# A two-stage kernel: another order of the work within a step, and the first expert block begun before the attention's end

### Which function is being tuned?

```
xn = layernorm(x)
q = elu(xn @ Wq.T + bq) + 1;  k = elu(xn @ Wk.T + bk) + 1;  v = xn @ Wv.T + bv
kv = einsum('bthd,bthe->bhde', k, v)                     # sums over the sequence, by head
den = einsum('bthd,bhd->bth', q, k.sum(axis=1))
attn = (einsum('bthd,bhde->bthe', q, kv) / clip(den, 1e-6))  @ Wo.T + bo
probs = softmax(xn @ Wg);  topw, topi = top_k(probs, 2);  topw = topw / sum(topw)
combine = sum(one_hot(topi) * topw)
y_e = relu(xn @ W1[e]) @ W2[e]                           # for 8 experts, 256 -> 512 -> 256
out = x + attn + sum_e combine_e * y_e
```

### What does the change do?

- The order of the pieces within a step changes on ScalarE (the high parts of the turned queries and rows ahead of the keys' and queries' parts) and on VectorE (the queries' low parts and the adds ahead of the rest, the routing pieces later). VectorE's steps after the 64th get a loop of their own, in which `tables` comes at step 65 in place of 68; on TensorE the `sums` of these steps come first.
- The bias row of the output projection, a product of 2 contracted rows and 256 columns for each tile, is a product of 128 contracted rows (all but two hold zeros) and 512 columns for each pair of tiles.
- The PSUM tiles `ps_g` and `ps_kq` change places, so that the first expert block's `ps_x` and `ps_h` lie in the banks of `ps_t` and `ps_g`.
- The loads of the first two expert blocks are issued at step 82 in place of 93. TensorE transposes the first block's rows at step 90, among the output projections, and does its first layer with no wait for the last adds; those waits stand after it, before the second block's transposes. VectorE makes that block's low parts at steps 89 and 91; ScalarE waits for the last products of the attention before it writes `hts`.

The diff, cut to its core:

```diff
         wvs = sb(c, "wvs", [P, HALVES, C])
         wos = sb(c, "wos", [P, HALVES, C])
         bv_c = sb(c, "bv_c", [P, HALVES])
-        bo_both = sb(c, "bo_both", [2, C], F32R)
-        ones_two = sb(c, "ones_two", [2, P], F32R)
+        bo_both = sb(c, "bo_both", [P, C], F32R)
+        ones_all = sb(c, "ones_all", [P, P], F32R)
         head_mask = sb(c, "head_mask", [P, P])
         kqf = sb(c, "kqf", [P, KRING + QRING * TILES, C])
...
 
-        ps_t, ps_kq, ps_g, ps_o, ps_m = psums(
-            ("ps_t", [P, HALVES, GT]), ("ps_kq", [P, 2, GT]), ("ps_g", [P, HALVES, GT]),
+        ps_t, ps_g, ps_kq, ps_o, ps_m = psums(
+            ("ps_t", [P, HALVES, GT]), ("ps_g", [P, HALVES, GT]), ("ps_kq", [P, 2, GT]),
             ("ps_o", [P, 2, C]), ("ps_m", [P, GT]))
         ps_x, ps_h, ps_y = psums(
             ("ps_x", [P, 2, HALVES, BLOCK]), ("ps_h", [P, 2, FU, 2, BLOCK]), ("ps_y", [P, 2, SUB, C]))
...
             return None
+
+        LAST_GROUP = NT + TILES * (GROUPS - 1)
+        FIRST_LOADS, FIRST_TURN = LAST_GROUP + LAST[WEIGH], LAST_GROUP + LAST[REST] + 1
 
         def unit(x):
...
-            LAST_LOAD = NT + TILES * (GROUPS - 1) + LAST[ADD] - 2
-
             for at in range(SLOTS):
-                if at == LAST_LOAD + 1:
+                if at == FIRST_LOADS:
                     a_ended(sp)
                     sp.wait_ge(table_ready, 4)
...
+            nc.scalar.copy(bo_both[0:2, :], bo_raw[:, :]).then_inc(bo_hi, 1)
             normalize(1, range(TILES))
 
             for at in range(SLOTS):
                 n, t = at // TILES, at % TILES
                 s, v = sequence_end(at)
                 w, u = unit(at)
-                if at < TT:
-                    key_parts(at)
-                    copy_logits(at)
-                    query_parts_of(at)
-                    exponential(at)
                 if s is not None and v == 2:
                     copy_sums(s)
                 if s is not None and v == 4:
                     copy_turned(s)
                 if s is not None and v == 8:
                     leading_m(s)
+                if w is not None and u == (1 if w < UNITS - 1 else 0):
+                    gate_exp(w)
                 g = attention(at, LEAD)
                 if g is not None:
                     leading_q(g)
-                if w is not None and u == (1 if w < UNITS - 1 else 0):
-                    gate_exp(w)
                 if at < TT:
                     if t == 1 and n + 1 < GROUPS:
                         leading_xn(n + 1)
+                    key_parts(at)
+                    copy_logits(at)
+                    query_parts_of(at)
+                    exponential(at)
                     if at % 2 == 0 and at // 2 < CHUNKS:
                         leading_ffn(at // 2)
                     if t > 1 and n + 2 < GROUPS:
@@ -691,7 +693,6 @@
 
             act.wait_ge(table_ready, 4)
             a_ended(act)
-            attention_ended(act)
 
             def leading_xg(b, k):
...
                         leading_w1(b + 1, (k + 1) % STEP, p + (k + 1) // STEP, 0)
+                    if first:
+                        act.wait_ge(o_ready, 2 * GROUPS)
                     leading_h(b, k, 0)
                     if more:
...
                 s, v = sequence_end(at)
                 w, u = unit(at)
                 last_unit = w == UNITS - 1
-                if 0 <= at - 1 < TT:
+                if at >= TT:
+                    continue
+                g = attention(at, REST)
+                if g is not None:
+                    rest_of_q(g)
+                g = attention(at, ADD)
+                if g is not None:
+                    add_attention(g, 0)
+                g = attention(at, ADD, 1)
+                if g is not None:
+                    add_attention(g, 1)
+                if at > 0:
                     key_query(at - 1)
+                if s is not None and v == 2:
+                    copy_sums(s)
+                if s is not None and v == 6:
+                    mask_kv(s)
+                if t == 2 and n + 1 < GROUPS:
+                    rest_of_xn(n + 1)
+                if s is not None and v == 8:
+                    rest_of_m(s)
                 if w is not None and u == 0:
                     top_half(w, 1)
                     pick(w)
-                if s is not None and v == 8:
-                    rest_of_m(s)
-                if w is not None and u == (0 if last_unit else 1):
+                if w is not None and u == 1:
                     weights(w)
-                if w is not None and u == (1 if last_unit else 2):
+                if w is not None and u == 2:
                     slots(w)
-                if s is not None and v == 2:
-                    copy_sums(s)
+                if t == 2 and n + 3 < GROUPS:
+                    tile_stats(n + 3, range(TILES))
+                    tile_moments(n + 3)
+                if at % 2 == 1 and at // 2 < CHUNKS:
+                    rest_of_ffn(at // 2)
+                if at % UT == 5:
+                    top_half(at // UT, 0)
+                g = attention(at, WEIGH)
+                if g is not None:
+                    weigh(g)
+                g = attention(at, SCALE)
+                if g is not None:
+                    invert(g)
+                    scale(g)
+
+            def rest_of_xg(b, k):
+                dve.wait_ge(xg_hi, b + 1)
+                nc.vector.tensor_tensor(xgs[:, k % 2, LO], ps_x[:, k % 2], xgs[:, k % 2, HI].bitcast(F32), ALU.subtract
+                                        ).then_inc(xg_split, 1)
+
+            def rest_of_w1(b, k, u):
+                dve.wait_ge(w1_hi, FU * b + u + 1)
+                nc.vector.tensor_tensor(w1b[:, k % 2, u, :, LO], w1raw[:, k % 2, :, u * BLOCK:(u + 1) * BLOCK],
+                                        w1b[:, k % 2, u, :, HI].bitcast(F32), ALU.subtract).then_inc(w1_split, 1)
+
+            for at in range(TT, SLOTS):
+                s, v = sequence_end(at)
+                last, past = UNITS - 1, at - TT
+                if past == 0:
+                    key_query(TT - 1)
+                    top_half(last, 1)
+                    pick(last)
+                    weights(last)
+                if past == 1:
+                    slots(last)
+                if v == 6 and s == B - 1:
+                    mask_kv(s)
                 g = attention(at, REST)
                 if g is not None:
                     rest_of_q(g)
-                if at < TT and t == 2 and n + 1 < GROUPS:
-                    rest_of_xn(n + 1)
+                if past == 2:
+                    copy_sums(B - 1)
                 g = attention(at, ADD)
                 if g is not None:
                     add_attention(g, 0)
-                g = attention(at, SCALE) if at >= TT else None
+                g = attention(at, SCALE)
                 if g is not None:
                     invert(g)
                     scale(g)
                 g = attention(at, ADD, 1)
                 if g is not None:
                     add_attention(g, 1)
-                if s is not None and v == 6:
-                    mask_kv(s)
-                if at < TT:
-                    if t == 2 and n + 3 < GROUPS:
-                        tile_stats(n + 3, range(TILES))
-                        tile_moments(n + 3)
-                    if at % 2 == 1 and at // 2 < CHUNKS:
-                        rest_of_ffn(at // 2)
-                if at < TT and at % UT == 5:
-                    top_half(at // UT, 0)
+                if past == 1:
+                    tables()
+                if v == 11 and s == B - 1:
+                    rest_of_m(s)
                 g = attention(at, WEIGH)
                 if g is not None:
                     weigh(g)
-                g = attention(at, SCALE) if at < TT else None
-                if g is not None:
-                    invert(g)
-                    scale(g)
-                if at == TT + 4:
-                    tables()
+                if at == FIRST_TURN - 1:
+                    for u in range(FU):
+                        rest_of_w1(0, 0, u)
+                if at == FIRST_TURN + 1:
+                    rest_of_xg(0, 0)
 
             dve.wait_ge(table_ready, 4)
             attention_ended(dve)
...
                 else:
                     pe.wait_ge(o_added, 2 * g)
                 bank, parts = out_bank(g, pair), query_parts(g)
+                nc.tensor.matmul(bank, ones_all[:, :], bo_both[:, :].unsqueeze(1).to_broadcast([P, 2, C]), start=True, stop=False)
                 for a_ in range(2):
-                    nc.tensor.matmul(bank[:, a_], ones_two[:, :], bo_both[:, :], start=True, stop=False)
                     cols = slice((2 * pair + a_) * P, (2 * pair + a_ + 1) * P)
                     for h in range(HALVES):
                         ins = product(bank[:, a_], lambda j: parts[:, j, h, cols], lambda j: ms[:, g // GB % 2, j, h],
-                                      False, h == HALVES - 1)
```

(44 more changed lines are left out.)

### What does the profiler show before the change?

The page is one execution under the profiler, slowest core; times in us unless marked ns, Lnnn a source line. Parts: engine busy times, 40 slices in busy tenths (PEclk is TensorE's granted clock), DMA queues, the critical chain, the costliest instruction groups (busy, mean ns, idle before and its releaser), DMA issues.

```text
span 833.7 us, 19312 instructions
## 1 busy us (share of the span) xinstructions
PE 746.8 (90%) x5580; PEld 708.5 (85%) x5581; DVE 516.3 (62%) x1273; ACT 446.6 (54%) x1048; POOL 425.0 (51%) x388
## 2 busy tenths in 40 slices
PE   5897796978877985897999999999999999999992
PEld 4787786877777874777999999999999999999992
DVE  5675977767667568765556555565555656556550
ACT  5997865455554421114555555655556555565550
POOL 5257773627277547000555546555464554645544
PEclk9999989899989987698999999999999999999996
DMA  6245553424334324256777777777777677777753
GB/s 189 79 133 150 162 172 110 163 76 134 124 130 156 110 94 159 77 187 194 168 183 162 187 168 165 181 162 182 174 169 182 159 185 164 173 185 157 185 93 39
DMA packets 74578, 125.53 MB, mean 151 GB/s; under 512 B 8994, under 2 KB 32548, under 8 KB 74532
## 3 DMA queue, kind: packets, MB, share of 16 engines
q1 hardware_dynamic: 46132, 85.69, 32.6%
q0 software_dynamic: 27168, 37.70, 24.2%
q10 hardware_dynamic: 1232, 1.57, 0.6%
HBM read 78.86 MB, written 46.07 MB: 150 GB/s over the span
## 4 chain that ended last, share of the span: by engine, by line
PE 76%; ACT 7%; DVE 7%; issue 5%; DMA 2%; POOL 2%; SPq 0%; POOLq 0%; ACTq 0%; DVEq 0%
PE ps_h L1121 24%; PE ps_y L1121 24%; PE ps_o L1121 6%; PE ps_kq L1121 6%; PE ps_g L1162 4%; PE ps_x L1285 4%; PE ps_t L1210 2%; PE ps_t L1132 2%; PE ps_o L1228 2%; ACT xa L588 1%; DVE qs L919 1%; ACT kqf L609 1%; ACT kqf L601 1%; POOL rows_by_expert L536 1%; ACT kqf L620 1%
## 5 line engine op out<-in xcount | busy, mean ns | idle before, releaser
L569 POOL DMA_INDIRECT out<-ys,token_u x142 | 234.2, 1650 | 264.1 <-issue 99.8
L1121 PE MATMUL ps_y<-w2s,hts 128*128 x1704 | 220.9, 286 | 0.0
L1121 PE MATMUL ps_h<-xgs,w1b 128*128 128x256 f32 x1704 | 214.1, 282 | 2.8 <-DVE xgs L1081 2.8
L1121 PEld LDWEIGHTS ps_h<-xgs,w1b 128*128 128x128 f32 x1704 | 207.5, 190 | 3.4 <-DVE xgs L1081 3.4
L1121 PEld LDWEIGHTS ps_y<-w2s,hts 128*128 128x128 f32 x1704 | 208.2, 191 | 0.0
L536 POOL DMA_INDIRECT rows_by_expert<-xa,slot_u x124 | 132.0, 1064 | 89.1 <-DVE slot_u L857 44.4
L1092 DVE TENSOR_TENSOR w1b<-w1raw,w1b 128x512 fp32r<-128x512 f32 x142 | 97.5, 687 | 126.7 <-ACT w1b L704 126.7
L715 ACT ACTIVATE ys<-ps_y,factor 128x256 f32<-128x256 f32 x142 | 59.6, 471 | 131.4 <-PE ps_y L1121 131.4
L1121 PE MATMUL ps_kq<-wkq,xns 128*128 128x264 f32 (+1 forms) x768 | 117.0, 303 | 7.1 <-ACT logits L615 3.7
L1121 PEld LDWEIGHTS ps_kq<-wkq,xns 128*128 128x128 f32 x768 | 104.0, 195 | 13.6 <-issue 5.5
L1086 DVE SCALAR_TENSOR_TENSOR hts<-ps_h,hts 128x512 fp32r<-128x512 f32 x142 | 97.0, 683 | 5.1 <-ACT hts L709 5.1
(11 more groups left out here) (155 smaller groups left out, 787.1 us busy)
## 6 DMA issues: line engine op xcount, KB each, us to landing
w1raw<-in_L_ffn_W SPq DMA_DIRECT2D x71, 512.0 KB
xg<-rows_by_expert SPq DMA_DIRECT2D x71, 266.0 KB, 3.3
xr<-in_L_attn_x SPq DMA_DIRECT2D x32, 256.0 KB, 3.6
out<-xr SPq DMA_DIRECT2D x32, 256.0 KB, 2.5
xt<-in_L_attn_x SPq DMA_DIRECT2D x15, 512.0 KB
wraw<-in_L_ffn_W SPq DMA_DIRECT2D x14, 256.0 KB, 3.0
out<-ys,token_u POOLq DMA_INDIRECT x142, 4.4
rows_by_expert<-xa,slot_u POOLq DMA_INDIRECT x124, 2.9
```

The costliest lines, as they stand in the source:

```text
L569: pool.indirect_dma_start(out_tokens, bass.IndirectOffsetOnAxis(ap=token_u[:, k, s:s + 1], axis=0), ys[:, k, s], None, compute_op=ALU.add) ...
L1121: ins = nc.tensor.matmul(out, stationary(s_), moving(m_), start=first and i == 0, stop=last and i == len(PASSES) - 1)
```

### What were the times without the change?

| | before |
|---|---|
| median of 3 runs (lowest to highest) | 837.38 us (836.26 to 838.11) |
| the profiled execution's own time | 835.38 us |
| span of the profiled execution | 833.7 us |
| TensorE (PE) matmul busy | 746.8 us, 90% |
| VectorE (DVE) busy | 516.3 us, 62% |
| ScalarE (ACT) busy | 446.6 us, 54% |
| GpSimd (POOL) busy | 425.0 us, 51% |
| first output projection, first expert transpose | 117.9 us, 377.0 us |

### What did the forecast say?

TensorE was taken to pace the kernel but stand idle behind VectorE in the attention, with VectorE the next limit. Steady steps 18, bias product 5 and tail 12 made 35 us, so 802 us, range 782 to 824.

### Did it help?

Change in run time: -7.6%.

The kernel after takes 773.42 us (772.2 to 774.68, 4 runs) beside 836.82 us of the kernel before (836.12 to 838.11, 4 runs): a ratio of 0.9241, 95% interval 0.9221 to 0.9261, or 63.4 us gained. The span of its profiled execution is 773.0 us, before 833.7.

What follows compares the result with a forecast made beforehand.

Steps and rivals of the forecast that it cites:

- TensorE's waits behind VectorE: Attention: 17.4 us before turns of normalized rows and 11.6 before output projections, most of these 29 us expected to go.
- the slow clock: Between 170 and 300 us the granted clock is only 0.91; part of the slow-clock time was expected to go.
- the one for the steady steps: Attention steps: VectorE's awaited pieces move to the head of the step, counted at 18 us.
- the one for the bias product: Output projections: one 512-column product saves 0.3 us for each of 32 banks, some 9 us, 5 counted on the path.
- The third, for the tail: Tail: earlier routing tables and expert loads, and no wait for the last adds before the first expert layer, counted at 12 us.
- That discount: Steady steps: not all 29 us counted, as VectorE is busy 87.89 of 130 us and becomes the next limit.
- the estimate from the six projection products: Output projections: six 256-column products take 0.90 us, so one 512-column bias product was put at about 0.30 us.
- The gap between the last product of the attention and the first of the experts: Tail's end: first block no longer waits for the last adds, some 6 us, within the tail's 12 us.
- the wait behind the routing tables: Tail: TensorE waits 9.1 us for scaled queries, mostly behind the routing tables, which now come three steps earlier.
- The floor of 58 us: Tail: VectorE is busy 54.69 of 77 us and keeps that work, so the tail can't fall under about 58.
- The way to a slower kernel: Each step's keys and queries reach nearly full VectorE some 1.2 us later, ending at about 846 us; chance of slower 0.04.
- The expert blocks: After the tail: the expert blocks keep their order and their pace.

### Why was the prediction wrong?

It forecast 802 us with a range of 782 to 824; the kernel takes 773.4 us, below the range. The direction was right, and so was the main mechanism, TensorE's waits behind VectorE and the slow clock. Two terms of the sum were mis-sized, both too small: the one for the steady steps, and the one for the bias product. The third, for the tail (from the 64th step to the first expert product), was too large.

**The main cause of the gain is the order of the work within a step on VectorE and ScalarE.** With the two orders alone, the kernel took 796.4 us, 40.4 of the 63.4 us. VectorE's order alone gave 27.6 us. The prediction put 18 us on the steady steps. It had the 29 us of waits behind VectorE, 17.4 ahead of the turns of the normalized rows and 11.6 ahead of the output projections, and then took a discount because VectorE was busy for 87.89 of 130 us. That discount, which also left nearly nothing for the slow clock, is the step that failed. With the two orders alone VectorE is busy for 86% of the stretch from the first output projection to the 64th step, and TensorE waits there for 0.4 us in all. An engine may be nearly full and yet hold nobody up, if the pieces that others wait for come first in its list. The limit to compute was TensorE's own: it had 158 us of work in 184.5 us, and that at a clock of 0.92. Only in the whole change, where the shorter bias product leaves VectorE busy for 91% of the stretch, is TensorE idle again for 5.0 us of it, 1.7 of them behind VectorE by the trace.

The slow clock is the other half of that term. Between the first output projection and the 64th step the granted clock was 0.92 before and is 1.00 after; the clock has two levels, 1.2 and 2.4 GHz, so 0.92 is a stretch with some time at the lower one. In the kernel before it fell around such a wait: after 2.83 us of idle time behind VectorE, eight transposes took 1.94 us and three products of the key sums 1.49 us:

```profile
220.38 1.94 PE L1132 MATMUL ps_t<-ident,xa 128*128 128x128 f32 x8 [2.83 <-DVE qs L919]
222.11 1.49 PE L1162 MATMUL ps_g<-xa,kqf 128*128 128x257 f32 x3
```

In the kernel after the same eight, with no wait ahead of them, take 1.03 us, and four of the key sums 1.03 us:

```profile
161.49 1.03 PE L1167 MATMUL ps_t<-ident,xa 128*128 128x128 f32 x8
162.36 1.03 PE L1197 MATMUL ps_g<-xa,kqf 128*128 128x257 f32 x4
```

With the two orders alone TensorE's busy time in the stretch fell by 13.9 us for the same products. So a microsecond of wait cost about a microsecond and a half in this kernel: 26.4 us of waits carried 13.9 us of slow products with them. It is no fixed price. With VectorE's order alone, 9.9 us of idle time were left, with the clock at 0.99 and 2.4 us of slow products. With only the queries' low part moved, the instruction behind the largest wait, 15.6 us of idle time were left, with the clock still at 0.92 and 12.8 us of slow products, and the kernel gained 16.0 us. The waits for the adds were left there; whether they alone keep the clock down was not run. The Trainium skill, TensorE: Matmul & The Clock Gate, section "Why this matters for your kernels", warns against idle gaps between bursts of products, after which the lower clock returns; the two traces agree, with 1.94 us against 1.03 us for the same eight transposes.

**The saving by the bias product was put at 0.3 us for a bank and is 0.7.** The prediction put 5 us (9 at most) on it. With the new bias product alone the kernel gained 22.3 us, and with the old one put back alone in the kernel after it lost 13.4 us. The failed step is the estimate from the six projection products: it took their 0.90 us as the price of 256 columns at full size, 0.15 us each. But these 0.90 us already held a cost of the 2-row product ahead of them; with products of 128 rows in place of the 2-row ones the same six take 0.71 us. So a 2-row product cost 0.31 us instead of 0.11, and six products between two of them 0.19 us more: at full clock a bank took 2.33 us in place of 1.65. With two products of 128 rows and 256 columns, the kernel before already gained 18.6 of the 22.3 us, so the cause is the number of contracted rows.

That 32 banks at 0.68 us make 21.8 us, near the 22.3, is in part chance. The trace of that kernel has 13.1 us of the gain in the stretch, where 18 of the banks are, and only 3.6 in the tail, where TensorE waits for others; the rest lies where no bias product runs. In the changed kernel the stretch holds 9.5 us and the tail 7.3.

Does the 2-row product let the clock fall? In the stretch it does not: without it, and with the old order, the clock stayed at 0.92; with it, and the new order, it was 1.00. In the tail the question is open. The granted clock is 0.79 or 0.80 in all five traces with 2-row products and 0.85 to 0.87 in all three with 128 rows. With the 2-row products put back in the kernel after, TensorE stayed at the lower of its two levels for 13.3 us near the tail's end, and was busy for 13.24 of them; in the kernel after the same work took 6.9 us at a clock of 0.78. The windows from the wait ahead of that work to the first expert product, with the 2-row products put back and in the kernel after (length, then PE, PEld, DVE, ACT, POOL busy, granted clock, DMA share, GB/s):

```profile
320.70:334.00 13.30, 13.24 (x47) 10.70 (x48) 4.99 (x8) 1.10 (x2) 0.00 (x0) 0.50 0.44 154
312.50:319.40 6.90, 6.83 (x44) 6.68 (x45) 5.00 (x8) 1.10 (x2) 0.00 (x0) 0.78 0.56 205
```

Whether the rows do that, or the moment at which the wait ahead of it falls, no run took apart.

The trace also shows the form of the loss. In the kernel before, the weight load of the 2-row product starts with its own product, and the next load with the next product:

```profile
204.86 0.18 PEld L1228 LDWEIGHTS ps_o<-bo_both,ones_two 2*128 2x128 f32 x1
205.17 0.77 PEld L1121 LDWEIGHTS ps_o<-ms,qs 128*128 128x128 f32 x6
```

In the kernel after, the load of the bias weights starts at 164.55, ahead of the bias product's own start at 164.67, and the next load starts with that product, so that both are hidden:

```profile
164.55 0.19 PEld L1262 LDWEIGHTS ps_o<-bo_both,ones_all 128*128 128x128 f32 x1
164.67 1.61 PEld L1156 LDWEIGHTS ps_o<-ms,qs 128*128 128x128 f32 x12
```

The Trainium skill, TensorEngine Tiling (Array Packing), subsection "Key Properties", says that going from one tiling mode of the array to another drains it. Loads that can't run ahead on either side of the 2-row product are what such a drain would look like; that this product runs in another mode was not shown here, only that its row count costs the time.

**The tail was counted at 12 us and gave less, with one step inside it wrong.** The kernel with the whole change but the bias product took 786.8 us, 9.6 less than with the two orders alone. The traces show 4.1 us of it in the tail (78.8 to 74.7 us), and 2.2 against the 76.9 us of the kernel before. The rest of the 9.6 has no place in them: these two traced executions are 6.0 us apart in their spans. Of the 9.5 us by which the tail is shorter in the whole change, 7.3 came with the bias product. The gap between the last product of the attention and the first of the experts was put at 6 us, and was 5.6, all gone: before, the last six products began at 372.80 and the first expert product at 379.32, of which about 0.9 us were the six themselves; after, the expert products follow at once:

```profile
317.96 1.58 PE L1156 MATMUL ps_kq<-ms,qs_last 128*128 128x256 f32 x12
...
319.38 2.98 PE L1156 MATMUL ps_h<-xgs,w1b 128*128 128x256 f32 x24
```

But the wait behind the routing tables was counted as gained, and it only moved. The tables run three steps earlier and now stand ahead of an add whose bank the next projection needs. VectorE in the kernel after:

```profile
260.83 0.16 DVE L967 TENSOR_TENSOR pairs_f<-slot_base,region_base 128x8 f32<-128x8 f32 x1
...
268.06 0.23 DVE L1012 SCALAR_TENSOR_TENSOR landed_by<-apart,landed_base 128x70 int32<-128x70 f32 x1
268.20 0.42 DVE L868 COPY gs<-ps_g 128x257 f32<-128x257 f32 x1
268.66 0.29 DVE L871 COPY kvm<-gs 128x256 f32<-128x256 f32 x1
268.87 0.68 DVE L930 TENSOR_TENSOR xr<-ps_o,xr 128x512 f32<-128x512 f32 x1
```

The tables take from 260.83 to 268.3 us, and TensorE waits 8.5 us for that add, where it had waited 9.1 us for scaled queries, 7.0 of them in one piece. There is also a new wait, VectorE for the rows that the add reads:

```profile
DVE xr L930 <- DMA xr<-in_L_attn_x: 5.4, 1, 5.4
```

A later wait of TensorE's, 4.0 us, is for the add that stood there. The pair is there too with the 2-row bias products put back (5.7 and 3.6 us); with the two orders alone VectorE's longest wait for such rows is 2.4 us, and TensorE's for a later add 0.2 us. That the early loads of the expert blocks bring it about fits, but no run took them away. The floor of 58 us that the prediction gave for the tail, by VectorE's work, was not reached: the tail takes 67.4 us with 55.97 us of VectorE's work in it.

**The way to a slower kernel did not come about, but turned round.** As the prediction had it, ScalarE's new order would bring keys and queries late to a nearly full VectorE. On top of VectorE's order, ScalarE's gained 13.2 us: VectorE's low part needs ScalarE's high part of the same rows, and had waited 6.4 us for it when VectorE alone was reordered.

**The expert blocks** kept their pace, as said: 454.4 us before and 453.6 after, from the first expert product to the end.

### What carries over to other kernels?

List what other engines wait for, and put those pieces first in each engine's step, the producer's order together with the consumer's; a nearly full engine is no reason to expect little of it (86% busy here, with 0.4 us of waits for it), as long as the engine that it feeds has the idle time. Price the waits on TensorE with the slow products behind them, by the busy time of the same products in a stretch with the clock at 1.00, and expect that part only when most of the waits go. A product with few contracted rows amid full ones is to be priced with what stands around it, from the start of the product ahead to the start of the one behind; zeros in 126 more rows were cheaper here. A long piece that is moved on a busy engine moves its wait with it, unless an idle stretch takes it in.

### What did the runs show of the hardware?

A matmul of 2 contracted rows and 256 columns between matmuls of 128 rows took 0.31 us from its start to the next at full clock, and the six between two such took 0.90 us; with 128 rows it took 0.11 us and they 0.71 us. Its weight load lasted the same, 0.18 us against 0.19 us, but did not run ahead. The Trainium skill, TensorE: Matmul & The Clock Gate, section "Why this matters for your kernels", has a lone matmul of 32 rows take as long as one of 128. That is another case than this one: here, between full products, one of 2 rows took nearly three times as long as one of 128, and for this use the measurement decides. No run had 32 rows, or such products one behind another, so what a 2-row product costs among its like stays open.

Being busy did not bring the clock back at once: with 2-row products among its work, TensorE ran at the lower level through 13.3 us in which it was busy for 13.24.
